# Splitting the attention product of a two-layer graph kernel into three fp32r passes

## The chip, the cores and the metric

The kernel runs on one core of a Trainium2 chip. The metric is the device time of one execution in microseconds (us); the median of several runs counts, lower is better. The engines are named as the profile names them: PE is TensorE (matmuls), PEld its weight loads, DVE is VectorE, ACT is ScalarE, POOL is GpSimd, SP issues DMAs. Each engine takes its instructions in the order in which they are written for it, and the engines meet only at semaphores.

## The reference

There are 64 graphs of 128 nodes; x has 256 features per node, adj is 128x128 per graph. A hypergraph convolution layer with residual and layer norm is followed by an attention layer with residual and layer norm:

```python
def _L1_gnn_ref(x, adj, Wq_w, Wq_b, Wk_w, Wk_b, Wv_w, Wv_b):
    query = jnp.einsum('bnd,od->bno', x, Wq_w) + Wq_b
    keyt = jnp.einsum('bnd,od->bno', x, Wk_w) + Wk_b
    value = jnp.einsum('bnd,od->bno', x, Wv_w) + Wv_b
    weight = jnp.einsum('bqd,bkd->bqk', query, keyt)
    weight = adj * jnp.exp(weight)
    weight = weight / jnp.sum(weight, axis=2, keepdims=True)
    return jnp.einsum('bqk,bkd->bqd', weight, value)
x = _layernorm(x + _L0_gnn_ref(x, adj, ...), axis=-1)
x = _layernorm(x + _L1_gnn_ref(x, adj, ...), axis=-1)
```

The last einsum is the attention product. Everything is float32.

## The kernel before

All work goes by pairs of graphs (G = 2), 32 pairs in all. It is a software pipeline written out by hand: in iteration k, PE works on pair k (adjacency, node matrix), pair k-1 (first convolution), pair k-2 (second convolution), pair k-3 (transposing x1, z, values, scores) and pair k-4 (attention). Each engine has a function `iteration` that lists its steps in the order in which it does them; a loop runs four iterations per lap of the program, and the first and last iterations are written out. Below, a "lap" is one iteration, one pair.

Around the change the order is as follows. PE: `sh` for graph 1 and graph 0 (line 403), `x1_transposed` (422), `attention` (465), `adj_transposed` (363), `out2` of graph 1 (lines 299 to 301), `out1` twice, `out2` of graph 0, `node_matrix`, `z_transposed`, `values`, `sx`, `scores`. ACT: `copy_values` (val, 622) at the end of an iteration, then in the next one `normalise_h` twice (583), `exponential` (e_mat, 631), `split_sx` (sx_hi, 569), `split_sh` of graph 1 (sh_hi, 590), `normalise_y` (642), `split_sh` of graph 0, `copy_adjT` (552), `split_x1T` (598). DVE: `score_bias` (r_bias, 860), moments, `node_weights`, `normalise_x1` (x, 844), `split_sx` (sx_lo, 804), `split_sh` of graph 1 (sh_lo, 827), `attention` (den_rec 866, y_pre 871), `incidence` (749 to 755), `split_sh` of graph 0, and so on. POOL: three small powers for the layer norms (981), then `weigh` (1042), which multiplies e_mat by adjT to give pT, then the residual work.

Most products run already as three passes of type fp32r: an operand is split in a rounded part (hi, written by an ACT copy that rounds) and a rest (lo, written by a DVE subtraction), and `three_passes` (lines 298 to 301) adds hi·hi, hi·lo and lo·hi in one PSUM bank. The attention product is one fp32 matmul per graph, with pT (128x128) stationary and val (128x258: 256 values, the score column D, and a column of ones at D+1 that sums the weights) moving:

```python
def attention(p):
    wait(pe, val_copied, p.number + 1)
    wait(pe, pT_ready, p.number + 1)
    for g in range(G):
        wait(pe, pre1_done[g], p.back(-FIRST_AHEAD).clamped + 1)
        last = pe.matmul(b_att[g][:, 0:D + 2], pT[:, g, :], val[:, g, :], start=True, stop=True)
    last.then_inc(att_done, 1)
```

`adj_transposed` waits for sx_lo, `out2` of graph 1 for sh_hi and sh_lo of graph 1.

Of the kernel before, what the change touches and what calls it, by code (L numbers as in the profile page):

```python
# [70 lines left out]
def build(nc, x, adj, w1, b1, gamma, beta, w2, b2, wq_w, wq_b, wk_w, wk_b, wv_w, wv_b, out):  # L71
# [31 lines left out]
    with ExitStack() as ctx:  # L103
# [74 lines left out]
        val = sb("val", [P, G, D + 2])  # L178
        r_bias = sb("r_bias", [P, G])
        e_mat = sb("e_mat", [P, G, C])  # L180
        pT = sb("pT", [P, G, C])
        den_rec = sb("den_rec", [P, G])
# [49 lines left out]
        val_copied, exp_done, y_ready = sem("val_copied"), sem("exp_done"), sem("y_ready")  # L232
# [64 lines left out]
        def _(pe):  # L297
# [140 lines left out]
            def values(p):  # L438
                if p.exists():
                    wait(pe, x1T_hi_ready, p.number + 1)  # L440
                    wait(pe, x1T_lo_ready, p.number + 1)
                    wait(pe, val_copied, p.back(1).number + 1)
# [46 lines left out]
            pe.wait_ge(consts_set, 4)  # L489
# [18 lines left out]
            pe.wait_ge(wvT_lo_ready, 4)  # L508
            over_pairs(pe, iteration, start=3)

        @block.scalar
        def _(act):
# [104 lines left out]
            def copy_values(p):  # L617
                if p.exists():
                    wait(act, att_done, p.back(1).number + 1)
                    wait(act, val_done, p.number + 1)  # L620
                    for g in range(G):
                        last = act.activation(val[:, g, 0:D + 1], b_val[g][:, 0:D + 1], ACT.Copy)  # L622
                    last.then_inc(val_copied, 1)

            def exponential(p):
                if p.exists():
# [6 lines left out]
                    last.then_inc(exp_done, 1)  # L633

# [52 lines left out]
            exponential(pair(PAIRS - 2))  # L687
            split_x1T(pair(PAIRS - 1))
# [8 lines left out]
        def _(dve):  # L697
# [33 lines left out]
            def split_wvT():  # L731
# [142 lines left out]
            def iteration(p):  # L874
# [218 lines left out]
```

## Time and profile before

| what | value |
|---|---|
| median of 3 runs | 492.51 us (490.18 to 492.52) |
| profiled execution, span from first to last instruction | 488.5 us |
| PE busy | 465.7 us, 95% of the span |
| DVE, ACT, POOL busy | 388.6, 289.9, 288.8 us (80%, 59%, 59%) |
| HBM traffic | 48 GB/s over the span |

Of the profiled execution only the span is listed; what lies around it, 1.7 to 4.0 us, is the difference from the runs. Busy time is not the whole tale: an engine that waits in the right place can be on the path that sets the end, and an engine that is 95% busy leaves room for little else. So the rows below go from the shares to one lap of the pipeline, where each start time can be compared with the end of what it waited for.

### The profile page before, as it was taken

The page shows a single profiled execution, that of the slowest core. Times are in us where ns is not written, and L with a number is a line of the kernel's source. Part 1 is how long each engine was busy: PE and PEld are TensorE (multiplying, and loading weights), DVE is VectorE, ACT ScalarE, POOL GpSimd, SP SyncE. Part 2 cuts the span into 40 slices and gives each one's busy share as a digit, 9 for nine tenths or more (in the row PEclk, how much of TensorE's full clock was granted, in tenths as well). Part 3 has the DMA queues.
Part 4 walks back from the last instruction along what each step waited for, and adds up shares of the span by engine and source line. Part 5 has one row for each costly group of instructions (what it writes and reads, how often), then busy time and mean ns, then how long its engine had stood idle before and what let it go on. Part 6 is the DMA issues. An engine that isn't in the chain of part 4 may idle for free.

```text
span 488.5 us, 11844 instructions
## 1 busy us (share of the span) xinstructions
PE 465.7 (95%) x3448; PEld 438.7 (90%) x3448; DVE 388.6 (80%) x1294; ACT 289.9 (59%) x618; POOL 288.8 (59%) x428
## 2 busy tenths in 40 slices
PE   5979999999999999999999999999999999999971
PEld 5769999999999999999999999999999999999870
DVE  3587888888888888888888888888888888887742
ACT  3445566765566667655665765556667655666642
POOL 2245565567566655666665567666655666676532
PEclk9999999999999999999999999999999999999995
DMA  7311011101112110111111101111110111100001
GB/s 231 114 33 34 3 54 55 36 22 54 56 56 56 54 54 17 36 54 54 54 54 54 30 24 54 54 54 54 54 54 22 31 55 45 45 23 23 23 22 44
DMA packets 29311, 23.71 MB, mean 49 GB/s; under 512 B 2784, under 2 KB 28896, under 8 KB 29280
## 3 DMA queue, kind: packets, MB, share of 16 engines
q1 hardware_dynamic: 28160, 23.34, 15.6%
q8 instruction: 14, 0.23, 0.2%
q10 hardware_dynamic: 1056, 0.00, 0.1%
q0 software_dynamic: 64, 0.00, 0.1%
q14 instruction: 17, 0.14, 0.1%
HBM read 14.95 MB, written 8.39 MB: 48 GB/s over the span
## 4 chain that ended last, share of the span: by engine, by line
PE 89%; DVE 1%; issue 1%; ACT 1%; POOL 0%; ACTq 0%; POOLq 0%; DVEq 0%
PE bank L299 18%; PE bank L300 18%; PE bank L301 18%; PE bank L403 12%; PE bank L465 6%; PE bank L455 5%; PE bank L382 5%; PE bank L422 3%; PE bank L373 3%; PE bank L363 1%; ACT h_norm L583 0%; DVE y_pre L871 0%; POOL ln_rstd L981 0%; DVE ln_stats L779 0%; ACT val L622 0%
## 5 line engine op out<-in xcount | busy, mean ns | idle before, releaser
L981 POOL TENSOR_TENSOR ln_rstd<-ln_ve,neg_half 128x2 f32<-128x2 f32 x96 | 70.0, 729 | 93.7 <-DVE ln_ve L797 93.7
L576 ACT ACTIVATE h_relu<-h_pre 128x512 f32<-128x512 f32 x64 | 40.5, 632 | 103.8 <-DVE h_pre L812 103.6
L299 PE MATMUL bank<-w2g_hi,sh_hi 128*128 128x256 f32 x256 | 74.7, 292 | 0.8 <-DVE sh_lo L827 0.7
L301 PE MATMUL bank<-w2g_hi,sh_lo 128*128 128x256 f32 x256 | 72.2, 282 | 0.0
L300 PE MATMUL bank<-w2g_lo,sh_hi 128*128 128x256 f32 x256 | 72.1, 281 | 0.0
L403 PE MATMUL bank<-s_mat,h_norm 128*128 128x128 f32 x512 | 63.1, 276 | 3.2 <-ACT h_norm L583 3.2
L403 PEld LDWEIGHTS bank<-s_mat,h_norm 128*128 128x128 f32 x512 | 59.7, 192 | 3.8 <-issue 2.9
L583 ACT ACTIVATE h_norm<-h_relu,ln_shift,ln_rstd 128x512 f32<-128x512 f32 x64 | 48.5, 810 | 6.7 <-DVE ln_shift L820 6.7
L966 POOL TENSOR_TENSOR hb<-adjT,zero_row 128x2 f32<-128x2 f32 x32 | 6.5, 202 | 75.7 <-ACT adjT L552 75.7
L299 PEld LDWEIGHTS bank<-w2g_hi,sh_hi 128*128 128x128 f32 x256 | 48.2, 188 | 3.0 <-issue 1.7
L299 PE MATMUL bank<-w1T_hi,sx_hi 128*128 128x512 f32 x128 | 50.9, 397 | 0.0
L300 PE MATMUL bank<-w1T_lo,sx_hi 128*128 128x512 f32 x128 | 50.7, 396 | 0.0
L301 PE MATMUL bank<-w1T_hi,sx_lo 128*128 128x512 f32 x128 | 50.6, 395 | 0.0
L300 PEld LDWEIGHTS bank<-w2g_lo,sh_hi 128*128 128x128 f32 x256 | 48.3, 189 | 1.3
L812 DVE SCALAR_TENSOR_TENSOR h_pre<-bank,dn,b_rows 128x512 f32<-128x512 f32 x64 | 47.6, 745 | 1.1 <-PE bank L301 1.1
L301 PEld LDWEIGHTS bank<-w2g_hi,sh_lo 128*128 128x128 f32 x256 | 48.2, 188 | 0.0
L613 ACT ACTIVATE zT<-bank,small 128x256 f32<-128x256 f32 x64 | 26.9, 472 | 33.5 <-PE bank L301 33.5
L827 DVE TENSOR_TENSOR sh_lo<-bank,sh_hi 128x512 fp32r<-128x512 f32 x64 | 43.8, 684 | 1.4 <-ACT sh_hi L590 1.4
L1008 POOL TENSOR_TENSOR resid<-x_in,beta_term 128x512 f32<-128x512 f32 x32 | 41.6, 1299 | 5.3 <-POOL beta_term L999 4.7
L779 DVE BATCH_NORM_STATS2 ln_stats<-h_relu 128x6 f32<-128x512 f32 x64 | 43.8, 684 | 0.5 <-ACT h_relu L576 0.4
L1035 POOL TENSOR_TENSOR x_bv<-x,bv_rows 128x512 f32<-128x512 f32 x32 | 41.3, 1289 | 3.1 <-DVE y_pre L871 3.1
L999 POOL TENSOR_TENSOR beta_term<-beta_term,b_half 128x512 f32<-128x512 f32 x32 | 41.4, 1294 | 0.0
(107 smaller groups left out, 1339.9 us busy)
## 6 DMA issues: line engine op xcount, KB each, us to landing
x_in<-in_x_dram SPq DMA_DIRECT2D x32, 256.0 KB, 2.9
out_dram<-y SPq DMA_DIRECT2D x32, 256.0 KB, 2.2
adj_in<-in_adj_dram SPq DMA_DIRECT2D x32, 128.0 KB, 2.6
w_nat<-in_L_gnn_W_dram SPq DMA_DIRECT2D x2, 512.0 KB, 5.1
b_rows<-in_L_gnn_b_dram SPq DMA_DIRECT2D x1, 256.0 KB, 7.7
wq_nat<-in_L_gnn_Wq_w_dram SPq DMA_DIRECT2D x1, 256.0 KB, 6.8
wk_nat<-in_L_gnn_Wk_w_dram SPq DMA_DIRECT2D x1, 256.0 KB, 8.1
wv_nat<-in_L_gnn_Wv_w_dram SPq DMA_DIRECT2D x1, 256.0 KB, 6.9
```

Source lines behind the costliest of these rows:

```text
L299: pe.matmul(psum, hi, r_hi, start=start, stop=False)
L300: pe.matmul(psum, hi, r_lo, start=False, stop=False)
L301: return pe.matmul(psum, lo, r_hi, start=False, stop=stop)
L403: last = pe.matmul(b_conv2[g][:, hc * C:(hc + 1) * C], h_norm[:, g, hc * P:(hc + 1) * P], s_mat[:, p.slot, g, 0:C], start=True, stop=True)
L583: act.activation(h_norm[:, g, :], h_relu[:, g, :], ACT.Identity, scale=ln1_rstd[:, g:g + 1], bias=ln1_shift[:, g:g + 1]).then_inc(h_ready[ ...
L779: dve.bn_stats(stats[:, g, :], src[:, g, :]).then_inc(stats_done[g], 1)
L812: dve.scalar_tensor_tensor(h_pre[:, g, :], b_out1[g][:, :], dn[:, p.slot, g:g + 1], b1_rows[:, :], ALU.mult, ALU.add).then_inc(pre1_done[g ...
L827: dve.tensor_tensor(sh_lo[:, g], b_conv2[g][:, :].rearrange("p (c n) -> p c n", c=HC), sh_hi[:, g].bitcast(F32), ALU.subtract).then_inc(sh ...
L981: pool.tensor_tensor(rstd[:, :], ve[:, :], neg_half[:, :], ALU.pow).then_inc(rstd_done, 1)
L999: pool.tensor_tensor(beta_term[:, :, :], beta_term[:, :, :], b2_half[:, :].unsqueeze(1).to_broadcast([P, G, D]), ALU.add).then_inc(beta_bi ...
L1008: pool.tensor_tensor(resid[:, p.slot], x_in[:, p.slot], beta_term[:, :, :], ALU.add).then_inc(resid_ready, 1)
L1035: pool.tensor_tensor(x1_bv[:, :, :], x1[:, :, :], bv_rows[:, :].unsqueeze(1).to_broadcast([P, G, D]), ALU.add).then_inc(x1_bv_ready, 1)
```

## The change

The attention product goes through `three_passes`. pT gets a rounded copy pT_hi (a new ACT copy, 128x256, that waits for POOL's pT) and a rest pT_lo (a new DVE subtraction, 128x256, that waits for pT_hi). val becomes val_hi (the same ACT copies, now 256 wide) and val_lo (two new DVE subtractions, 128x256, out of PSUM). The score column is read by `score_bias` straight from PSUM, in two instructions for one before. The columns of ones and zeros are set once. PE waits for the hi and lo parts of both operands; POOL's `weigh` waits for pT_lo of the pair before in place of its attention; `values` on PE waits for val_lo and r_bias of the pair before in place of val.

```diff
@@ PE
-                    wait(pe, val_copied, p.number + 1)
-                    wait(pe, pT_ready, p.number + 1)
+                    wait(pe, val_hi_ready, p.number + 1)
+                    wait(pe, val_lo_ready, p.number + 1)
+                    wait(pe, pT_hi_ready, p.number + 1)
+                    wait(pe, pT_lo_ready, p.number + 1)
                     for g in range(G):
                         wait(pe, pre1_done[g], p.back(-FIRST_AHEAD).clamped + 1)
-                        last = pe.matmul(b_att[g][:, 0:D + 2], pT[:, g, :], val[:, g, :], start=True, stop=True)
+                        last = three_passes(b_att[g][:, 0:D + 2], pT_hi[:, g, :], pT_lo[:, g, :],
+                                            val_hi[:, g, :], val_lo[:, g, :], True, True)
@@ ACT
-                        last = act.activation(val[:, g, 0:D + 1], b_val[g][:, 0:D + 1], ACT.Copy)
-                    last.then_inc(val_copied, 1)
+                        last = act.activation(val_hi[:, g, 0:D], b_val[g][:, 0:D], ACT.Copy)
+                    last.then_inc(val_hi_ready, 1)
...
+            def split_pT(p):
+                if p.exists():
+                    wait(act, att_done, p.back(1).number + 1)
+                    wait(act, pT_ready, p.number + 1)
+                    act.activation(pT_hi[:, :, :], pT[:, :, :], ACT.Copy).then_inc(pT_hi_ready, 1)
...
                 exponential(p.back(4))
+                split_pT(p.back(4))
                 split_sx(p.back(1))
@@ DVE
-                    wait(dve, val_copied, p.number + 1)
-                    dve.tensor_scalar(r_bias[:, :], val[:, :, D], bqbk, None, ALU.add).then_inc(r_ready, 1)
+                    wait(dve, val_hi_ready, p.number + 1)
+                    for g in range(G):
+                        last = dve.tensor_scalar(r_bias[:, g:g + 1], b_val[g][:, D:D + 1], bqbk, None, ALU.add)
+                    last.then_inc(r_ready, 1)
+
+            def split_values(p):
...
+                    for g in range(G):
+                        last = dve.tensor_tensor(val_lo[:, g, 0:D], b_val[g][:, 0:D], val_hi[:, g, 0:D].bitcast(F32),
+                                                 ALU.subtract)
+                    last.then_inc(val_lo_ready, 1)
+
+            def split_pT(p):
...
+                    wait(dve, pT_hi_ready, p.number + 1)
+                    dve.tensor_tensor(pT_lo[:, :, :], pT[:, :, :], pT_hi[:, :, :].bitcast(F32),
+                                      ALU.subtract).then_inc(pT_lo_ready, 1)
...
                 node_weights(p.back(1))
+                split_values(p.back(4))
                 normalise_x1(p.back(3))
+                split_pT(p.back(4))
                 split_sx(p.back(1))
@@ POOL
-                    wait(pool, att_done, p.back(1).number + 1)
+                    wait(pool, pT_lo_ready, p.back(1).number + 1)
```

On ACT, in an iteration of the steady part, before (each row is the line, the operation, what it writes and reads, its width, and what it waits for):

```order
L631 ACTIVATE e_mat<-bank,r_bias 128x128 [waits scores_done,r_ready,pT_ready]
L631 ACTIVATE e_mat<-bank,r_bias 128x128
L569 ACTIVATE sx_hi<-bank 128x512 [waits out1_done_g1,sx_done_g1,sx_done_g0,out1_done_g0]
L590 ACTIVATE sh_hi<-bank 128x512 [waits shT_done_g1,out2_done_g1]
L642 ACTIVATE y<-y_pre,ln_shift,ln_rstd 128x256 [waits shift3,rstd3]
```

and in the changed kernel, at the same place on ACT:

```order
L642 ACTIVATE e_mat<-bank,r_bias 128x128 [waits scores_done,r_ready,pT_ready]
L642 ACTIVATE e_mat<-bank,r_bias 128x128
L650 ACTIVATE pT_hi<-pT 128x256 [waits pT_ready,att_done]
L580 ACTIVATE sx_hi<-bank 128x512 [waits out1_done_g1,sx_done_g1,sx_done_g0,out1_done_g0]
L601 ACTIVATE sh_hi<-bank 128x512 [waits shT_done_g1,out2_done_g1]
L659 ACTIVATE y<-y_pre,ln_shift,ln_rstd 128x256 [waits shift3,rstd3]
```

The copy of pT now stands between the exponential and sx_hi, sh_hi and y, which follow it on ACT. On DVE, before:

```order
L767 SCALAR_TENSOR_TENSOR dn<-s_mat,dn_rec 128x2 [waits dn_inverted]
L844 TENSOR_SCALAR x<-u,ln_mv,ln_rstd 128x256 [waits rstd2,x1_bv_ready,x1T_done]
L844 TENSOR_SCALAR x<-u,ln_mv,ln_rstd 128x256
L804 TENSOR_TENSOR sx_lo<-bank,sx_hi 128x512 [waits sx_hi_ready,out1_done_g1,out1_done_g0]
L827 TENSOR_TENSOR sh_lo<-bank,sh_hi 128x512 [waits sh_hi_g1,out2_done_g1]
```

and in the changed kernel, at the same place on DVE:

```order
L790 SCALAR_TENSOR_TENSOR dn<-s_mat,dn_rec 128x2 [waits dn_inverted]
L892 TENSOR_TENSOR val_lo<-bank,val_hi 128x256 [waits val_hi_ready,att_done]
L892 TENSOR_TENSOR val_lo<-bank,val_hi 128x256
L867 TENSOR_SCALAR x<-u,ln_mv,ln_rstd 128x256 [waits rstd2,x1_bv_ready,x1T_done]
L867 TENSOR_SCALAR x<-u,ln_mv,ln_rstd 128x256
L900 TENSOR_TENSOR pT_lo<-pT,pT_hi 128x256 [waits pT_hi_ready,att_done]
L827 TENSOR_TENSOR sx_lo<-bank,sx_hi 128x512 [waits sx_hi_ready,out1_done_g1,out1_done_g0]
L850 TENSOR_TENSOR sh_lo<-bank,sh_hi 128x512 [waits sh_hi_g1,out2_done_g1]
```

val_lo stands ahead of the normalised x1, and pT_lo ahead of sx_lo and sh_lo.

## Rows read from the trace of the kernel before

**Rows 1.** The page: span, and busy time of each engine with its share.
```profile
span 488.5 us, 11844 instructions
...
PE 465.7 (95%) x3448; PEld 438.7 (90%) x3448; DVE 388.6 (80%) x1294; ACT 289.9 (59%) x618; POOL 288.8 (59%) x428
```

**Rows 2.** Busy time by stretch; behind the engines the granted clock, DMA share, GB/s.
```profile
35.00:40.00 5.00, 3.46 (x29) 3.29 (x29) 3.31 (x14) 4.03 (x7) 1.00 (x3) 1.00 0.00 0
...
200.00:250.00 50.00, 50.00 (x385) 47.80 (x384) 41.86 (x144) 32.33 (x71) 30.61 (x46) 1.00 0.12 39
...
480.00:485.00 5.00, 0.85 (x2) 0.12 (x1) 2.18 (x9) 0.25 (x1) 1.05 (x3) 0.50 0.15 52
```

**Rows 3.** Waits between 60 and 450 us: who for whom, total, times, longest.
```profile
DVE sx_lo L804 <- ACT sx_hi L569: 16.8, 28, 0.6
...
PEld bank L299 <- issue: 0.2, 1, 0.2
```

**Rows 4.** Timeline of PE: start, length, line, operands; first and last steady attention.
```profile
52.25 1.04 PE L465 MATMUL bank<-val,pT 128*128 128x258 f32 x4
...
446.02 1.04 PE L465 MATMUL bank<-val,pT 128*128 128x258 f32 x4
```

**Rows 5.** Timeline of PE within one lap, around its attention.
```profile
257.79 0.28 PE L299 MATMUL bank<-wvT_hi,x1T_hi 128*128 128x258 f32 x1
257.91 0.28 PE L300 MATMUL bank<-wvT_lo,x1T_hi 128*128 128x258 f32 x1
...
262.81 0.60 PE L422 MATMUL bank<-ident,x 128*128 128x128 f32 x4
263.24 1.04 PE L465 MATMUL bank<-val,pT 128*128 128x258 f32 x4
264.12 0.38 PE L363 MATMUL bank<-ident,adj_in 128*128 128x128 f32 x2
264.25 0.36 PE L299 MATMUL bank<-w2g_hi,sh_hi 128*128 128x256 f32 x1
```

**Rows 6.** Timelines of POOL, ACT and DVE in the same lap.
```profile
262.22 0.74 POOL L1042 TENSOR_TENSOR pT<-adjT,e_mat 128x256 f32<-128x256 f32 x1
...
261.95 0.61 ACT L569 ACTIVATE sx_hi<-bank 128x512 fp32r<-128x512 f32 x1
262.43 0.62 ACT L590 ACTIVATE sh_hi<-bank 128x512 fp32r<-128x512 f32 x1
...
268.63 0.63 ACT L576 ACTIVATE h_relu<-h_pre 128x512 f32<-128x512 f32 x1 [3.21 <-DVE h_pre L812]
269.16 0.58 ACT L605 ACTIVATE x1T<-bank 128x512 f32<-128x512 f32 x1
...
261.36 0.73 DVE L844 TENSOR_SCALAR x<-u,ln_mv,ln_rstd 128x256 f32<-128x256 f32 x2
262.69 0.69 DVE L804 TENSOR_TENSOR sx_lo<-bank,sx_hi 128x512 fp32r<-128x512 f32 x1 [0.60 <-ACT sx_hi L569]
263.30 0.68 DVE L827 TENSOR_TENSOR sh_lo<-bank,sh_hi 128x512 fp32r<-128x512 f32 x1
```

**Rows 7.** Groups by line and shape: busy us and mean ns of one.
```profile
L860 DVE TENSOR_SCALAR r_bias<-val,small 128x2 f32<-128x2 f32 x32 | 7.3, 229 | 18.0 <-ACT val L622 17.9
...
L715 DVE TENSOR_TENSOR w2g_lo<-w2g,w2g_hi 128x1024 fp32r<-128x1024 f32 x1 | 1.2, 1224 | 0.3 <-ACT w2g_hi L531 0.3
...
L531 ACT ACTIVATE w2g_hi<-w2g 128x1024 fp32r<-128x1024 f32 x1 | 1.0, 1048 | 0.0
```

**Rows 8.** Timeline of the last iterations: restarts after a wait, all engines.
```profile
461.77 0.68 DVE L827 TENSOR_TENSOR sh_lo<-bank,sh_hi 128x512 fp32r<-128x512 f32 x1
...
462.59 0.36 PE L299 MATMUL bank<-w2g_hi,sh_hi 128*128 128x256 f32 x1 [0.53 <-DVE sh_lo L827]
...
477.81 0.20 POOL L1028 TENSOR_TENSOR ln_shift<-ln_neg,ln_rstd 128x2 f32<-128x2 f32 x1
...
478.12 1.09 ACT L642 ACTIVATE y<-y_pre,ln_shift,ln_rstd 128x256 f32<-128x256 f32 x2 [0.81 <-POOL ln_shift L1028]
```

More of the change, by code:

```diff
@@ L177, in build @@
         zT = sb("zT", [P, DC, G, C])
-        val = sb("val", [P, G, D + 2])
+        val_hi = sb("val_hi", [P, G, D + 2], F32R)
+        val_lo = sb("val_lo", [P, G, D + 2], F32R)
+        one_zero = sb("one_zero", [P, 2])
         r_bias = sb("r_bias", [P, G])
@@ L181, in build @@
         pT = sb("pT", [P, G, C])
+        pT_hi = sb("pT_hi", [P, G, C], F32R)
+        pT_lo = sb("pT_lo", [P, G, C], F32R)
         den_rec = sb("den_rec", [P, G])
@@ L441, in values @@
                     wait(pe, x1T_lo_ready, p.number + 1)
-                    wait(pe, val_copied, p.back(1).number + 1)
+                    wait(pe, val_lo_ready, p.back(1).number + 1)
+                    wait(pe, r_ready, p.back(1).number + 1)
                     for g in range(G):
@@ L488, in _ @@
             w1_transposed()
-            pe.wait_ge(consts_set, 4)
+            pe.wait_ge(consts_set, 5)
             node_matrix(pair(0))
@@ L508, in _ @@
             pe.wait_ge(wvT_lo_ready, 4)
+            pe.wait_ge(val_ends_set, 2 * G)
             over_pairs(pe, iteration, start=3)
@@ L687, in _ @@
             exponential(pair(PAIRS - 2))
+            split_pT(pair(PAIRS - 2))
             split_x1T(pair(PAIRS - 1))
@@ L737, in split_wvT @@
                                   ALU.subtract).then_inc(wvT_lo_ready, 1)
-                dve.wait_ge(consts_set, 4)
+                dve.wait_ge(consts_set, 5)
                 for t in (wvT_hi, wvT_lo):
                     dve.tensor_copy(t[:, :, D + 1:D + 2], zero_row[:, :].unsqueeze(2)).then_inc(wvT_lo_ready, 1)
+                for g in range(G):
+                    dve.tensor_copy(val_hi[:, g, D:D + 2], one_zero[:, :]).then_inc(val_ends_set, 1)
+                for g in range(G):
+                    dve.tensor_copy(val_lo[:, g, D:D + 2], zero_row[:, :]).then_inc(val_ends_set, 1)
             def incidence(p):
@@ L858, in score_bias @@
                     wait(dve, exp_done, p.back(1).number + 1)
-                    wait(dve, val_copied, p.number + 1)
-                    dve.tensor_scalar(r_bias[:, :], val[:, :, D], bqbk, None, ALU.add).then_inc(r_ready, 1)
+                    wait(dve, val_hi_ready, p.number + 1)
+                    for g in range(G):
+                        last = dve.tensor_scalar(r_bias[:, g:g + 1], b_val[g][:, D:D + 1], bqbk, None, ALU.add)
+                    last.then_inc(r_ready, 1)
+            def split_values(p):
+                if p.exists():
+                    wait(dve, att_done, p.back(1).number + 1)
+                    wait(dve, val_hi_ready, p.number + 1)
+                    for g in range(G):
+                        last = dve.tensor_tensor(val_lo[:, g, 0:D], b_val[g][:, 0:D], val_hi[:, g, 0:D].bitcast(F32),
+                                                 ALU.subtract)
+                    last.then_inc(val_lo_ready, 1)
+            def split_pT(p):
+                if p.exists():
+                    wait(dve, att_done, p.back(1).number + 1)
+                    wait(dve, pT_hi_ready, p.number + 1)
+                    dve.tensor_tensor(pT_lo[:, :, :], pT[:, :, :], pT_hi[:, :, :].bitcast(F32),
+                                      ALU.subtract).then_inc(pT_lo_ready, 1)
             def attention(p):
@@ L940, in _ @@
             score_bias(pair(PAIRS - 2))
+            split_values(pair(PAIRS - 2))
             moments_can_start(pair(PAIRS - 3), ln3)
@@ L943, in _ @@
             split_x1T(pair(PAIRS - 1))
+            split_pT(pair(PAIRS - 2))
             attention(pair(PAIRS - 2))
@@ L955, in _ @@
             pool.memset(zero_row[:, :], 0.0).then_inc(consts_set, 1)
-            pool.memset(val[:, :, D + 1:D + 2], 1.0).then_inc(consts_set, 1)
+            pool.memset(one_zero[:, 0:1], 0.0).then_inc(consts_set, 1)
+            pool.memset(one_zero[:, 1:2], 1.0).then_inc(consts_set, 1)
             pool.memset(hb[:, :, C + 1:C + 2], 1.0).then_inc(consts_set, 1)
```

6 lines of the change are left out of this document (4 added, 2 removed).

## The prediction

> **What bounds the kernel now.** I read the page first, then the busy time by stretch, then the waits of the steady part, then one lap of the timeline, engine by engine. The page gives PE 95% of a span of 488.5 us, DVE 80%, ACT and POOL 59% each [rows 1]. A stretch out of the middle shows PE busy for the whole of its 50 us, at a granted clock of 1.00 [rows 2], and the list of waits from 60 to 450 us has no wait of PE at all beyond 0.2 us of one weight load [rows 3]. So in the steady part PE sets the pace: from the first attention at 52.25 us to the one at 446.02 us lie 28 laps, 393.77 / 28 = 14.06 us each [rows 4]. That says where time is lost if PE stops, and it says that a shorter PE step is worth its length, but only as long as PE does not have to wait.
>
> The second thing to see is how little slack there is ahead of the attention. In the lap shown POOL's pT starts at 262.22 us and takes 0.74, so it ends at 262.96 [rows 6]; PE comes to the attention at 263.24 [rows 5]. PE is 0.28 us behind pT. The out2 matmuls of graph 1, two steps later on PE, start at 264.25 [rows 5], and their last input, sh_lo, ends at 263.30 + 0.68 = 263.98 [rows 6]: 0.27 us of slack. Both slacks are what the change draws on.
>
> **The change part by part.**
>
> PE's own work. The attention takes PE from 263.24 to 264.12, 0.88 us for two graphs [rows 5]. Six fp32r passes replace it, each with a moving operand 258 wide, like those of the values step, where starts lie 0.12 us apart [rows 5]: 6 x 0.12 = 0.72. PE saves 0.16 us in a lap, if it is still the bound. The Trainium skill (FP8 and Floating Point Precision, section TensorE Precision Notes) says that a true FP32 matmul is four passes through the array; three for four would be 0.66 us, a saving of 0.22. The row for a pass of this very shape is nearer than a ratio, so 0.16 stands.
>
> The chain from pT to the attention. Two steps come in, one behind the other: ACT copies pT to pT_hi, and DVE subtracts to pT_lo. No row shows a copy from SBUF, 128x256, on ACT; I work it out from two others: h_relu, also read from SBUF, takes 0.63 us at 512 wide [rows 6], and w2g_hi takes 1.048 us at 1024 wide [rows 7], so 0.42 us for each 512 more, and 0.63 - 0.21 = 0.42 at 256. What it takes away from ACT's next instruction is less: h_relu holds back its successor for 0.53 us [rows 6], so at 256 wide 0.53 - 0.21 = 0.32. (Bounds for that: 0.21, the pure difference, and 0.55, half of the 1.09 us that two y of the same width take [rows 8].) The subtraction, in the same way: w2g_lo takes 1.224 us at 1024 [rows 7], sx_lo 0.69 at 512 [rows 6], so 0.42 at 256. Hand-overs: from POOL to ACT 0.11 us (ln_shift ends at 478.01, y starts at 478.12 [rows 8]), from ACT to DVE 0.13 us (sx_hi ends at 262.56, sx_lo starts at 262.69 [rows 6]), from DVE to PE 0.14 us (sh_lo ends at 462.45, PE restarts at 462.59 [rows 8]). Counted from the end of pT, PE can begin the attention at 0.11 + 0.42 + 0.13 + 0.42 + 0.14 = 1.22 us; before, it began at 0.28. PE waits 0.94 us in each lap. This cost is not covered by anything, since PE does its steps in order.
>
> What queues behind it on ACT and DVE. ACT used to go from e_mat straight to sx_hi at 261.95, which is before pT even starts [rows 6]. Now it first stands waiting for pT, and sx_hi, sh_hi, y and the rest stand behind that wait. From the end of pT: pT_hi starts at 0.11, sx_hi at 0.11 + 0.32 = 0.43 and ends at 1.04 (0.61 long), and sx_lo starts on DVE at 1.04 + 0.13 = 1.17 (pT_lo, from 0.66, is past by then). sx_lo holds DVE for 0.61 (262.69 to 263.30), so sh_lo starts at 1.78; sh_hi, at 0.43 + 0.48 + 0.62 + 0.13 = 1.66, is in time for it. sh_lo ends at 1.78 + 0.68 = 2.46, and PE can start out2 at 2.46 + 0.14 = 2.60 us after pT (all [rows 6] but the last hop). Before, out2 started at 264.25 - 262.96 = 1.29. So out2 comes 1.31 us later against pT. PE waits there a second time: attention from 1.22 to 1.94, then 0.22 for the two adjacency transposes, 2.16, then idle to 2.60. The 0.16 us that PE saves lies inside that second wait and is worth nothing.
>
> The rest. Score_bias is two instructions in place of one of 229 ns [rows 7], ahead of the last layer norm's moments, on which POOL's power ahead of pT waits; I take 0.03 us of delay for pT, between 0 and 0.14. The two val_lo are ahead of x on DVE; at half of sx_lo's width each holds it for 0.61 less half of w2g_lo's extra 0.53, 0.35 us: x moves from 261.36-262.09 [rows 6] to an end of 262.8, and PE's x1_transposed from 262.81 [rows 5] to about 262.94. That is hidden by the wait for pT_lo, which ends at 264.2; if that cover were gone it would cost the 0.13. val_hi is one column narrower than val: nothing. The new waits of `values` (val_lo and r_bias of the pair before) and of POOL's weigh (pT_lo of the pair before) are for things done most of a lap earlier: nothing. The constant columns are set once: nothing.
>
> What is late next? ACT is behind by 1.3 us at sx_hi, but has an idle gap of 3.21 us later in the lap, ahead of h_relu [rows 6]; adjT and x1T_hi fall in it. DVE is about 1.0 us late at incidence and 1.1 us late at the first convolution, while PE is 1.3 us late there, so DVE does not fall further behind. From out2 on, PE runs without a gap as before, so the next lap begins the same. One lap grows by 1.31 + 0.03 = 1.34 us, to 15.4.
>
> The sum. 29 attentions lie between 52.25 and 446.02 us, both counted [rows 4]: 29 x 1.34 = 38.9 us. The last three attentions, in a part of the program where PE waits anyway, pay the longer chain and get the shorter product: 0.94 - 0.16 = 0.8 each, 2.4 us. Together 41.3. The profiled execution spans 488.5 us; the median of the runs is 492.51, so 4.0 us lie around it (1.7 by the fastest run). 488.5 + 41.3 + 4.0 = 533.8, say 534 us.
>
> **The rivals.**
>
> *PE stays the bound and the kernel gains.* If pT_lo were ready within the 0.28 us that PE is behind pT today, each lap would be 0.16 us shorter: 492.5 - 30 x 0.16 = 487.7 us, faster by 1%. For it: PE is busy throughout, and its work does shrink. Against it: the new steps need 1.22 us by rows, over four times the slack, and a POOL-to-ACT and an ACT-to-DVE hand-over alone use up 0.24. The point at which it decides is 0.28 us from pT to pT_lo. 4%.
>
> *Only the attention is late.* If ACT and DVE reach sh_lo earlier than I add up, out2 follows the attention at once, and a lap grows by 0.94 - 0.16 + 0.03 = 0.8 us: 492.5 + 29 x 0.8 + 2.4 = 518. For it: the second wait is 0.44 us of a sum of eight terms. Against it: those terms are long and plain in the rows. 8%.
>
> *The delay goes on round the loop.* If adjT comes so late that incidence, the first convolution and with them h_norm are late for PE as well, PE waits a third time, ahead of sh. DVE has 41.86 us of work in 50 us, 11.8 us in a lap [rows 2], and gets about 1.1 us more (two val_lo, pT_lo), 12.9 of 15.4. For 1 us more per lap: 492.5 + 29 x 2.34 + 2.4 = 563 us. Against it: DVE's and ACT's delays at that place are below PE's. 6%.
>
> *The clock falls.* In the last stretches, where PE mostly waits, the granted clock is 0.50, the level of 1.2 GHz [rows 2]. If the new waits brought that about in every lap, PE's 14.06 us would take up to twice as long, and the kernel some 400 us longer, 900 us. Against it: from 35 to 40 us PE was busy for only 3.46 of 5 us, and the clock stayed at 1.00, 2.4 GHz [rows 2]; the new lap would keep PE busy for 13.9 of 15.4. The Trainium skill (TensorE: Matmul & The Clock Gate, section on HAM oscillation) warns of just this, a PE that goes cold between bursts; by that rule this change would be at risk, by the trace it is not yet. 1%.
>
> *The passes cost more than I think.* That three fp32r passes take as long as one fp32 product, so that the change does not do what it says, would not show: PE has 0.44 us to spare behind the attention. 2%, with the forecast's time.
>
> **How the numbers follow.** The forecast as added up has 79%, with the rival just named 81%; the gain 4%, the attention alone 8%, the longer delay 6%, the clock 1%. The forecast's own bounds: below, ACT's hold at 0.21 in place of 0.32, no delay by score_bias and hand-overs 0.03 shorter each give 1.34 - 0.11 - 0.03 - 0.09 = 1.11 us a lap, 527 us; above, 0.55 for 0.32, 0.14 for 0.03 and hand-overs 0.05 longer each give 1.34 + 0.23 + 0.11 + 0.15 = 1.83, 548 us. The range takes in the rival of the attention alone: 518 to 548. Left out are the gain, the longer delay and the clock, 11%, and what the forecast's bounds may miss, about 8%. A measurement of this kernel can tell about 0.5% from no change. Faster by more than that 0.04, within 0.01, slower 0.95.
>
> **What would show each step right or wrong.** On PE's timeline an idle time of about 0.9 us ahead of the attention, released by pT_lo, and one of about 0.4 us ahead of out2, released by sh_lo, in every steady lap; a lap of 15.4 us; attention starts 0.12 us apart. On ACT a wait of about 1 us for pT, behind e_mat; pT_hi 0.42 us, pT_lo 0.42 us long. POOL's pT starting at most 0.14 us later against val than before. The prediction is wrong if PE's first wait is released by something else, if out2 follows without a gap, if a third wait stands ahead of sh, or if the granted clock leaves 1.00 before the last iterations.

## The result and the profile after

| | before | changed |
|---|---|---|
| median | 491.78 us (4 runs, 490.18 to 492.52) | 538.17 us (4 runs, 537.02 to 538.42) |
| span of the profiled execution | 488.5 us | 536.6 us |
| one steady lap (28 laps, attention to attention) | 14.06 us | 15.48 us |

The ratio is 1.095, with a 95% interval from 1.092 to 1.099: the changed kernel is 46 us slower. The prediction said 534 us, 518 to 548.

The page of the changed kernel, against [rows 1]: span, busy time by engine, and the chain of work that ended last.

```profile
span 536.6 us, 12294 instructions
...
PE 484.5 (90%) x3512; PEld 446.8 (83%) x3512; DVE 443.5 (83%) x1426; ACT 299.4 (56%) x650; POOL 290.1 (54%) x429
...
PE 61%; ACT 13%; POOL 7%; issue 6%; DVE 5%; ACTq 1%; DVEq 0%; POOLq 0%
```

and the same chain in the kernel before:

```profile
PE 89%; DVE 1%; issue 1%; ACT 1%; POOL 0%; ACTq 0%; POOLq 0%; DVEq 0%
```

PE has fallen from 95% of the span to 90%, and the chain, which ran through PE for 89% of the span, now runs through ACT, POOL and DVE for a quarter of the time. Busy time by stretch says where, against [rows 2] (start and end, length, PE, PEld, DVE, ACT, POOL, granted clock, DMA share, GB/s):

```profile
35.00:40.00 5.00, 3.02 (x14) 3.05 (x15) 2.49 (x11) 2.60 (x4) 1.19 (x2) 0.57 0.00 0
...
200.00:250.00 50.00, 47.54 (x354) 43.98 (x353) 44.41 (x139) 29.48 (x64) 29.88 (x43) 1.00 0.14 39
```

In the middle PE is idle for 2.5 of 50 us where it had been busy throughout, at a clock of 1.00 as before (counted by starts, as below, it loses more: 1.42 of each 15.48). The first of the two rows is another matter: a clock of 0.57 for a moment at the start, to which I come back. The waits from 60 to 500 us, against [rows 3] (who for whom, total, times, longest):

```profile
ACT pT_hi L650 <- POOL pT L1088: 31.4, 28, 1.2
...
PE bank L305 <- DVE pT_lo L900: 12.5, 28, 1.0
...
PE bank L428 <- DVE x L867: 9.4, 28, 0.4
```

PE had no wait in this list; now it has two in each of 28 laps, one for pT_lo and one for x. A wait for sh_lo ahead of out2 does not stand in it. ACT stands 1.1 us a lap for pT. One lap of the timeline, in the order PE, POOL, ACT, DVE, against [rows 5, 6]:

```profile
268.96 1.95 PE L409 MATMUL bank<-s_mat,h_norm 128*128 128x128 f32 x16
271.25 0.66 PE L428 MATMUL bank<-ident,x 128*128 128x128 f32 x4 [0.34 <-DVE x L867]
272.34 0.36 PE L305 MATMUL bank<-val_hi,pT_hi 128*128 128x258 f32 x1 [0.43 <-DVE pT_lo L900]
272.54 0.28 PE L306 MATMUL bank<-val_lo,pT_hi 128*128 128x258 f32 x1
...
273.15 0.38 PE L369 MATMUL bank<-ident,adj_in 128*128 128x128 f32 x2
273.61 0.36 PE L305 MATMUL bank<-w2g_hi,sh_hi 128*128 128x256 f32 x1
...
270.22 0.82 POOL L1088 TENSOR_TENSOR pT<-adjT,e_mat 128x256 f32<-128x256 f32 x1
...
271.14 0.42 ACT L650 ACTIVATE pT_hi<-pT 128x256 fp32r<-128x256 f32 x1 [1.13 <-POOL pT L1088]
271.46 0.58 ACT L580 ACTIVATE sx_hi<-bank 128x512 fp32r<-128x512 f32 x1
...
269.39 0.76 DVE L892 TENSOR_TENSOR val_lo<-bank,val_hi 128x256 fp32r<-128x256 f32 x2
270.06 1.14 DVE L867 TENSOR_SCALAR x<-u,ln_mv,ln_rstd 128x256 f32<-128x256 f32 x2
271.66 0.43 DVE L900 TENSOR_TENSOR pT_lo<-pT,pT_hi 128x256 fp32r<-128x256 f32 x1 [0.46 <-ACT pT_hi L650]
272.17 0.69 DVE L827 TENSOR_TENSOR sx_lo<-bank,sx_hi 128x512 fp32r<-128x512 f32 x1
272.78 0.68 DVE L850 TENSOR_TENSOR sh_lo<-bank,sh_hi 128x512 fp32r<-128x512 f32 x1
```

and `sh` in the lap of [rows 5], from which the steps before are counted:

```profile
261.02 1.95 PE L403 MATMUL bank<-s_mat,h_norm 128*128 128x128 f32 x16
```

Read it from the end of pT, 270.22 + 0.82 = 271.04 us. The copy starts 0.10 later, the subtraction follows it, and PE begins the attention at 272.34, 1.30 us behind pT where it was 0.28. sh_lo ends at 273.46, and out2 starts at 273.61, 2.57 us behind pT where it was 1.29. So PE's steps drift apart. From `sh` (line 409) to x1_transposed it is 2.29 us, in place of 1.79 (261.02 to 262.81 in the lap of [rows 5]); to the attention another 1.09, in place of 0.43; to out2 another 1.27, in place of 1.01. That is 0.50 + 0.66 + 0.26 = 1.42 us, which is the whole of 15.48 - 14.06 (1.41 in the mean of 28 laps). The last part is PE's wait for sh_lo: from the adjacency to out2 it is 0.46 us (273.15 to 273.61) in place of 0.13. Starts are safer here than the idle times in brackets: those count from the modelled end of a matmul, which lies about 0.17 us behind the point where the next one could have started (x1_transposed "ends" at 263.41 in [rows 5], and the attention starts at 263.24).

The rest of the 48.1 us of span lies at both ends. The timeline of PE in the changed kernel, first and 29th attention and the last three, against [rows 4]:

```profile
55.89 0.36 PE L305 MATMUL bank<-val_hi,pT_hi 128*128 128x258 f32 x1 [0.69 <-DVE pT_lo L900]
...
489.24 0.36 PE L305 MATMUL bank<-val_hi,pT_hi 128*128 128x258 f32 x1 [0.96 <-DVE pT_lo L900]
...
504.54 0.36 PE L305 MATMUL bank<-val_hi,pT_hi 128*128 128x258 f32 x1 [1.50 <-DVE pT_lo L900]
...
517.23 0.55 PE L305 MATMUL bank<-val_hi,pT_hi 128*128 128x258 f32 x1 [2.53 <-DVE pT_lo L900]
...
527.37 0.55 PE L305 MATMUL bank<-val_hi,pT_hi 128*128 128x258 f32 x1 [4.02 <-DVE pT_lo L900]
```

and in the kernel before, the last three:

```profile
459.60 1.04 PE L465 MATMUL bank<-val,pT 128*128 128x258 f32 x4
...
469.91 1.11 PE L465 MATMUL bank<-val,pT 128*128 128x258 f32 x4 [0.21 <-issue]
...
478.79 2.06 PE L465 MATMUL bank<-val,pT 128*128 128x258 f32 x4 [2.71 <-issue]
```

The first attention is 3.64 us later (55.89 against 52.25), the 28 laps make 433.35 - 393.77 = 39.6, and from the 29th attention to the end it is 47.4 us in place of 42.5, 4.9 more. In the tail the three waits ahead of the attention grew by 1.50, 2.32 and 1.31 us.

### The profile page after: what moved, and what is told of

It reads as the page before. It is cut to its first block, busy times and chain, and to the rows that moved or that the text cites. A ratio compares the mean times of both kernels' runs of the same rounds, so it can differ in the third digit from the quotient of the medians.

```text
span 536.6 us, 12294 instructions
## 1 busy us (share of the span) xinstructions
PE 484.5 (90%) x3512; PEld 446.8 (83%) x3512; DVE 443.5 (83%) x1426; ACT 299.4 (56%) x650; POOL 290.1 (54%) x429
## 4 chain that ended last, share of the span: by engine, by line
PE 61%; ACT 13%; POOL 7%; issue 6%; DVE 5%; ACTq 1%; DVEq 0%; POOLq 0%
PE bank L305 21%; PE bank L307 18%; PE bank L306 18%; ACT h_norm L594 5%; POOL pT L1088 5%; ACT e_mat L642 3%; DVE pT_lo L900 3%; ACT val_hi L633 3%; ACT pT_hi L650 2%; PE bank L379 2%; PE bank L369 1%; POOL ln_rstd L1027 1%; PE bank L409 1%; POOL ln_shift L1074 1%; DVE r_bias L884 1%
## 5 line engine op out<-in xcount | busy, mean ns | idle before, releaser
L1027 POOL TENSOR_TENSOR ln_rstd<-ln_ve,neg_half 128x2 f32<-128x2 f32 x96 | 66.7, 695 | 102.0 <-DVE ln_ve L820 102.0
L409 PE MATMUL bank<-s_mat,h_norm 128*128 128x128 f32 x512 | 64.8, 281 | 3.2 <-ACT h_norm L594 3.2
L409 PEld LDWEIGHTS bank<-s_mat,h_norm 128*128 128x128 f32 x512 | 61.3, 196 | 3.9 <-issue 2.8
L1081 POOL TENSOR_TENSOR x_bv<-x,bv_rows 128x512 f32<-128x512 f32 x32 | 41.3, 1289 | 6.0 <-DVE y_pre L912 6.0
L1045 POOL TENSOR_TENSOR beta_term<-beta_term,b_half 128x512 f32<-128x512 f32 x32 | 41.3, 1291 | 0.0
```

The lines of the kernel that those rows point to most:

```text
L409: last = pe.matmul(b_conv2[g][:, hc * C:(hc + 1) * C], h_norm[:, g, hc * P:(hc + 1) * P], s_mat[:, p.slot, g, 0:C], start=True, stop=True)
L1027: pool.tensor_tensor(rstd[:, :], ve[:, :], neg_half[:, :], ALU.pow).then_inc(rstd_done, 1)
L1045: pool.tensor_tensor(beta_term[:, :, :], beta_term[:, :, :], b2_half[:, :].unsqueeze(1).to_broadcast([P, G, D]), ALU.add).then_inc(beta_bi ...
L1081: pool.tensor_tensor(x1_bv[:, :, :], x1[:, :, :], bv_rows[:, :].unsqueeze(1).to_broadcast([P, G, D]), ALU.add).then_inc(x1_bv_ready, 1)
```

## The experiments

All ratios are against the kernel before, run beside each, at a median of 491.4 to 491.7 us; a lap is the mean of the 28 laps behind the first attention. The theory: the lap is set by the way from pT over ACT and DVE to PE, and by what queues behind it; PE's own work and x no longer matter. The rivals: the passes cost, or val_lo's delay of x does.

**One pass in place of three.**

```diff
-                        last = three_passes(b_att[g][:, 0:D + 2], pT_hi[:, g, :], pT_lo[:, g, :],
-                                            val_hi[:, g, :], val_lo[:, g, :], True, True)
+                        last = pe.matmul(b_att[g][:, 0:D + 2], pT_hi[:, g, :], val_hi[:, g, :], start=True, stop=True)
```

> Leaves out two of the three passes of the attention product (hi x lo and lo x hi); the splitting on ACT and DVE and all waits stay, so only PE's own work shrinks, by 4 x 0.12 = 0.48 us in each lap. Theory (a lap is set by the chain pT, pT_hi, sx_hi, sx_lo, sh_lo to out2, and PE's work lies inside its waits): lap stays within 0.05 us of the changed kernel's 15.48, time 536 to 539, PE's wait ahead of out2 grows by about 0.5. Rival (PE's passes still set the pace): lap 15.0, time about 524.

535.91 us (536 to 539 expected), ratio 1.091 (1.086 to 1.095), lap 15.47. Two of three passes are gone and the lap is the same within 0.01 us. The timeline of PE in this kernel shows where the 0.5 us went:

```profile
255.71 0.48 PE L474 MATMUL bank<-val_hi,pT_hi 128*128 128x258 f32 x2 [0.43 <-DVE pT_lo L899]
256.38 0.41 PE L369 MATMUL bank<-ident,adj_in 128*128 128x128 f32 x2 [0.19 <-DVE sx_lo L826]
256.98 0.36 PE L305 MATMUL bank<-w2g_hi,sh_hi 128*128 128x256 f32 x1 [0.19 <-DVE sh_lo L849]
```

PE only comes earlier to the next two waits, for sx_lo and sh_lo. What DVE delivers sets the lap, not PE's passes.

**No hops: POOL writes pT rounded.** The copy on ACT and the subtraction on DVE go, val_lo stays ahead of x. This kernel leaves out the rest of pT, in whose place stands a tile of zeros, so it shows a price and is no replacement.

```diff
@@ PE
-                    wait(pe, pT_hi_ready, p.number + 1)
-                    wait(pe, pT_lo_ready, p.number + 1)
+                    wait(pe, pT_ready, p.number + 1)
@@ ACT
-                split_pT(p.back(4))
@@ DVE
+                dve.tensor_copy(pT_lo[:, :, :], zero_row[:, :].unsqueeze(2).to_broadcast([P, G, C])).then_inc(val_ends_set, 1)
...
-                split_pT(p.back(4))
@@ POOL
-                    wait(pool, pT_lo_ready, p.back(1).number + 1)
+                    wait(pool, att_done, p.back(1).number + 1)
...
-                    pool.tensor_tensor(pT[:, :, :], adjT[:, p.slot], e_mat[:, :, :], ALU.mult).then_inc(pT_ready, 1)
+                    pool.tensor_tensor(pT_hi[:, :, :], adjT[:, p.slot], e_mat[:, :, :], ALU.mult).then_inc(pT_ready, 1)
```

> POOL writes pT already rounded, and the rest of pT is left out (a constant zero tile takes its place in the third pass); so the two hops over ACT and DVE between pT and the attention are gone, while PE's three passes and the split of the values on DVE stay. Theory: the waits for pT_lo and sh_lo go; what is left is x, late by val_lo and slow beside POOL's pT (PE reaches x1_transposed at 3.81 us after val in place of 3.31), so a lap of about 14.4 to 14.5, time about 502 to 506. Rival (the hops are all that costs): lap 14.06 - 0.16 = 13.9, time about 487. Second rival (DVE's added load is what costs): lap above 15, time above 520.

503.35 us, ratio 1.024 (1.021 to 1.028), lap 14.45. The hops are worth 15.48 - 14.45 = 1.03 us a lap. What is left has one cause; the wait list of this kernel (60 to 480 us) has a single row for PE:

```profile
PE bank L428 <- DVE x L860: 9.6, 28, 0.4
```

**x ahead of val_lo, hops kept.**

```diff
-                split_values(p.back(4))
                 normalise_x1(p.back(3))
+                split_values(p.back(4))
                 split_pT(p.back(4))
```

> DVE normalises x1 before it forms val_lo; nothing else is changed. In the changed kernel the two x took 1.14 us where they took 0.73 before, beside POOL's pT, and PE waited 0.34 us for them. Theory: that wait lies ahead of the longer one for pT_lo and is covered; x takes 0.73 again, PE's wait ahead of x1_transposed goes and the one ahead of the attention grows by as much; lap within 0.1 us of 15.48, time 534 to 538. Rival (the late x is a cost of its own): lap 15.1, time about 527.

533.35 us, ratio 1.085 (1.081 to 1.090), lap 15.36, 0.12 less, a little more than the 0.1 I had allowed. The wait for x is gone and PE's wait for pT_lo has taken its place; waits of this kernel (60 to 480 us):

```profile
PE bank L305 <- DVE pT_lo L900: 23.9, 27, 1.0
```

That x was late cost at most 0.12 us while pT_lo was later. Most of what the lap did gain fits POOL: pT, ahead of the chain, takes 731 ns in the mean, in place of 822, now that x no longer runs beside it; that these 0.09 us are what the lap gained was not tested by itself.

**Both: no hops, and x ahead of val_lo.** (The two edits together.)

> As e2_pT_unsplit (the rest of pT left out, pT rounded by POOL, no hops over ACT and DVE), and besides x1 ahead of val_lo on DVE. What is left of the change on the path is PE's three passes for one product. Theory: no wait of PE in the steady part, lap 14.06 - 0.16 = 13.9, time about 486 to 489, 0.8% to 1% faster than before. Rival (DVE's extra val_lo still delays PE): lap 14.2 or more, slower than before.

492.26 us, ratio 1.000 (0.997 to 1.003, 10 runs), lap 14.00. No wait of PE is left in the steady part, and this is all that three passes for one fp32 product are worth on PE: 0.06 us a lap, 28 x 0.06 = 1.7 us, below what the measurement can tell. I had expected 0.16, and 486 to 489 us. The time of the profiled execution does not show the 1.7 us, because its first attention starts 3.2 us later than before (55.43 against 52.25), with a granted clock of 0.63 from 35 to 40 us. Against this kernel, the two delays can be priced each alone: val_lo ahead of x costs 14.45 - 14.00 = 0.45 us, the hops 15.36 - 14.00 = 1.36 us. Both together cost 1.48, not 1.81: they end at the same engine, and most of the earlier wait is hidden behind the later one.

**The copy of pT twice.** ACT makes a second copy, which nobody reads, ahead of the one that counts.

```diff
+                    act.activation(pT_two[:, p.slot % 2], pT[:, :, :], ACT.Copy)
                     act.activation(pT_hi[:, :, :], pT[:, :, :], ACT.Copy).then_inc(pT_hi_ready, 1)
```

> The changed kernel with ACT's copy of pT done twice, the first time into a tile that nobody reads; so 0.32 us more stand between pT and pT_hi, and ahead of sx_hi and sh_hi. Theory (every lap runs through this chain): lap 15.48 + 0.32 = 15.8, time about 547 to 549. Rival (ACT has idle time enough, the lap is set elsewhere): 538.

545.80 us, ratio 1.111 (1.106 to 1.115), lap 15.75. Each lap grows by 0.28 us. ACT's timeline in this kernel gives the hold of one copy, 275.16 - 274.83 = 0.33 us, against the 0.32 of the prediction:

```profile
274.83 0.42 ACT L651 ACTIVATE pT_two<-pT 128x256 fp32r<-128x256 f32 x1 [1.13 <-POOL pT L1090]
275.16 0.40 ACT L652 ACTIVATE pT_hi<-pT 128x256 fp32r<-128x256 f32 x1
```

So time added to this chain reaches the lap nearly in full: 0.28 of 0.33, a little less than the 0.32 and the 547 to 549 us that I had expected.

**sx and sh ahead of the copy.** From the kernel with x first, the two ACT copies that had queued behind pT_hi go ahead of it, and sx_lo ahead of pT_lo.

```diff
@@ ACT
-                split_pT(p.back(4))
                 split_sx(p.back(1))
                 split_sh(p.back(2), 1)
+                split_pT(p.back(4))
@@ DVE
-                split_pT(p.back(4))
                 split_sx(p.back(1))
+                split_pT(p.back(4))
                 split_sh(p.back(2), 1)
```

> As e3_x_first (x1 ahead of val_lo), and besides ACT does sx_hi and sh_hi ahead of pT_hi, and DVE sx_lo ahead of pT_lo; so nothing stands behind the wait for pT on ACT, and only sh_lo behind pT_lo on DVE. Theory: the second wait, ahead of out2, goes (about 0.2 us in e3_x_first), the one ahead of the attention stays; lap 15.34 - 0.2 = 15.1 to 15.2, time 527 to 530. Rival (what queues behind pT on ACT and DVE is the larger part): lap 14.7, time about 515. Rival (it costs nothing): 533.

525.08 us, ratio 1.069 (1.065 to 1.072), lap 15.03: the queueing was worth 15.36 - 15.03 = 0.33 us, more than the 0.2 that I had read off the waits, and the time is below the 527 to 530 expected. The timeline of this kernel, POOL, DVE and then PE:

```profile
262.70 0.73 POOL L1088 TENSOR_TENSOR pT<-adjT,e_mat 128x256 f32<-128x256 f32 x1
...
264.04 0.43 DVE L900 TENSOR_TENSOR pT_lo<-pT,pT_hi 128x256 fp32r<-128x256 f32 x1
...
264.72 0.36 PE L305 MATMUL bank<-val_hi,pT_hi 128*128 128x258 f32 x1 [0.89 <-DVE pT_lo L900]
...
265.53 0.38 PE L369 MATMUL bank<-ident,adj_in 128*128 128x128 f32 x2
265.67 0.37 PE L305 MATMUL bank<-w2g_hi,sh_hi 128*128 128x256 f32 x1
```

The wait ahead of the attention is all there (264.72 is 1.29 us behind the end of pT, 1.30 in the changed kernel), and out2 follows the adjacency after 0.14 us. The two costs of the prediction, the attention's own hops and what stands in line behind them, are thus two separate things, and this order removes the second alone. What stays, 15.03 - 14.00 = 1.03 us, is the hops ahead of the attention.

**The attention half a lap later.** The rest of the runs ask whether the hops can be hidden, with all of the work done. In the first try the attention moves on PE behind the node matrix, pT_hi behind sh_hi on ACT, val_lo and pT_lo behind sh_lo on DVE, and the result is taken in the next lap. The last layer norm's steps move back with it, and on POOL rstd_of_h goes ahead of the sum x_bv (`add_value_bias`).

```diff
@@ PE
-                attention(p.back(4))
                 adj_transposed(p)
...
                 node_matrix(p)
+                attention(p.back(4))
@@ ACT
-                split_pT(p.back(4))
                 split_sx(p.back(1))
                 split_sh(p.back(2), 1)
-                normalise_y(p.back(5))
+                split_pT(p.back(4))
...
                 split_x1T(p.back(3))
+                normalise_y(p.back(5))
@@ DVE
+                attention(p.back(5))
...
-                split_values(p.back(4))
                 normalise_x1(p.back(3))
-                split_pT(p.back(4))
                 split_sx(p.back(1))
                 split_sh(p.back(2), 1)
-                attention(p.back(4))
+                split_values(p.back(4))
+                split_pT(p.back(4))
@@ POOL
                 beta_term_scaled(p.back(2))
+                rstd_of_h(p.back(2))
                 add_value_bias(p.back(4))
-                rstd_of_h(p.back(2))
```

> The same split and three passes, but the steps stand elsewhere: PE does the attention after the node matrix, half a lap later; ACT copies pT_hi after sx_hi and sh_hi; DVE forms val_lo and pT_lo after sx_lo and sh_lo, and takes the attention's result at the start of the next lap. Theory (the cost of the change is the place of the hops in the lap, not the work): PE has no wait in the steady part, lap 14.06 - 0.16 = 13.9, time about 486 to 490. Rival (DVE, with about 13 us of work in a lap, cannot follow a lap of 13.9 in its fixed order): lap 14.3 to 14.8, time 500 to 515.

525.12 us, ratio 1.069 (1.065 to 1.072), lap 14.98. My theory missed by a whole microsecond a lap, and the time lies above the rival's 500 to 515 too. DVE's and POOL's timelines in this kernel show one reason that I had not thought of:

```profile
275.50 1.28 POOL L1081 TENSOR_TENSOR x_bv<-x,bv_rows 128x512 f32<-128x512 f32 x1 [0.38 <-DVE y_pre L912]
275.76 1.04 DVE L843 SCALAR_TENSOR_TENSOR ln_shift<-ln_mv,ln_rstd 128x2 f32<-128x2 f32 x1
```

A DVE instruction on two columns takes 1.04 us and ends when POOL's sum does (276.80 and 276.78). By line, this ln_shift took 161 ns in the mean before and 977 ns here. The edit itself put them side by side: ln_shift waits for rstd_of_h, and on POOL the long sum now follows rstd_of_h, where it used to come ahead of it.

**The same, POOL's long sums moved away.** x1_bv gets two buffers, and POOL's sums go where DVE does not need its short steps.

```diff
@@ POOL
                 beta_term_scaled(p.back(2))
-                rstd_of_h(p.back(2))
+                beta_term_biased(p.back(2))
                 add_value_bias(p.back(4))
+                rstd_of_h(p.back(2))
...
                 first_row(p)
-                beta_term_biased(p.back(2))
-                residual(p.back(2))
                 edge_weights(p)
+                residual(p.back(2))
```

> As e5_retimed, in which DVE's small steps ln_shift and be took 0.98 and 0.82 us (0.16 and 0.48 before), ending with POOL's long sums beside them; here those sums stand elsewhere on POOL (x1_bv gets two buffers and is formed at the start of the lap, beta_term ahead of it, resid behind hb). Theory (DVE had no idle time in e5_retimed, and those waits beside POOL are what it lost): DVE 14.95 - 0.8 - 0.6 or less, so PE is the bound again, lap 13.9 to 14.0, time 490 to 497 (the first iterations and the end are longer than before by the later attention). Rival (the waits are not due to POOL): ln_shift stays near 1 us and the lap near 14.95.

516.53 us, ratio 1.051 (1.048 to 1.053), lap 14.63. The groups by line of this kernel (busy us, mean ns):

```profile
L776 DVE TENSOR_SCALAR be<-count 128x2 f32<-128x2 f32 x32 | 5.4, 169 | 3.4
...
L843 DVE SCALAR_TENSOR_TENSOR ln_shift<-ln_mv,ln_rstd 128x2 f32<-128x2 f32 x32 | 5.2, 161 | 7.4 <-POOL ln_rstd L1027 4.6
```

The small DVE steps are short again (be was 823 ns in the run above, and 482 in the kernel before), so they were long because of the sums beside them, and the edits win 0.35 us a lap. The time still missed the 490 to 497 that I had expected. In the trace the lap is now held by the steps from the values to h_norm, e_mat, sx_hi, sx_lo and sh_lo up to out2, 259.98 to 264.61 us, about as long as before (259.50 to 264.25); the attention used to fill PE's time there, and no longer does. That reading was not tested by itself.

**The attention one whole lap later, in its old place.** val_hi, val_lo and x1_bv get two buffers; pT_hi and pT_lo are made late in the lap, behind everything that PE waits for; x goes ahead of val_lo.

```diff
-    LAG = 5
+    LAG = 6
@@ PE
                 x1_transposed(p.back(3))
-                attention(p.back(4))
+                attention(p.back(5))
@@ ACT
                 exponential(p.back(4))
-                split_pT(p.back(4))
                 split_sx(p.back(1))
...
                 split_x1T(p.back(3))
+                split_pT(p.back(4))
@@ DVE
-                split_values(p.back(4))
                 normalise_x1(p.back(3))
-                split_pT(p.back(4))
+                split_values(p.back(4))
                 split_sx(p.back(1))
                 split_sh(p.back(2), 1)
-                attention(p.back(4))
+                attention(p.back(5))
...
                 first_conv(p.back(1), 0)
+                split_pT(p.back(4))
```

> The same split and the same three passes, but PE does the attention of a pair one whole lap later, at the place in the lap where it did it before; pT_hi, pT_lo and val_lo then have a lap to become ready (two buffers for val_hi, val_lo and x1_bv; pT_hi and pT_lo behind x1T_hi and the first convolution, val_lo behind x1). Theory (in e5_retimed and f3_retimed_ports the chain from val over h_norm, e_mat, sx_hi, sx_lo and sh_lo to out2 stayed at 4.6 us, and PE missed the attention as work to fill it; the hops themselves cost only where they stand ahead of PE): no wait of PE in the steady part, lap 14.0 as in f4_unsplit_x_first, time 489 to 494, no difference from before that can be measured, although all of the change's work is done. Rival (DVE's and ACT's added work costs wherever it stands): lap above 14.5, time above 505.

497.03 us, ratio 1.012 (1.010 to 1.014), lap 14.03. PE's timeline in this kernel, with no wait in it:

```profile
264.86 0.60 PE L428 MATMUL bank<-ident,x 128*128 128x128 f32 x4
265.22 0.36 PE L305 MATMUL bank<-val_hi,pT_hi 128*128 128x258 f32 x1
265.42 0.28 PE L306 MATMUL bank<-val_lo,pT_hi 128*128 128x258 f32 x1
...
266.02 0.38 PE L369 MATMUL bank<-ident,adj_in 128*128 128x128 f32 x2
266.27 0.36 PE L305 MATMUL bank<-w2g_hi,sh_hi 128*128 128x256 f32 x1
```

That settles the cause from the other side: with both splits, all passes and every hop kept, but off the way to PE, the cost of 1.42 us a lap is gone. The time is still above the 489 to 494 that I had expected, and the interval, 1.010 to 1.014, lies above 1: what remains is a pipeline one lap longer, whose ends the expectation had put at nothing. The first attention starts 16.9 us later than before (69.16 against 52.25), and the end comes 10.3 us sooner behind the 28th (46.2 us in place of 56.5, since less is left to do there); with 0.8 us gained in the 27 laps between, the span is 5.8 us longer, 494.3. No version here beats the kernel before; what PE can save by the three passes is the 1.7 us above, 0.35%.

## Why the prediction was right, and where it was off

*The mechanism* is the predicted one. The 1.34 us a lap came out as 1.41, from the parts that were named. pT_hi takes 0.42 us and pT_lo 0.43 (0.42 each predicted); the attention starts 1.30 us behind pT (1.22; the last hand-over, from pT_lo's end at 272.09, is 0.25 in place of 0.14); out2 starts 2.57 us behind it (2.60); ACT waits 1.13 us (about 1). The rest of the difference is pT itself, which ends 2.08 us behind the start of `sh` in place of 1.94, 0.14 later where 0.03 was allowed, 0.08 of it because pT takes longer. The queueing behind pT_hi, 0.37 of the prediction (1.31 - 0.94), is 0.33 by itself in the run with sx first. POOL's pT starts 2.78 us behind the values, 2.72 before (at most 0.14 more predicted). Of the rivals, none came: PE did not stay the bound, out2 is held up a second time (by its start, 0.33 us, where about 0.4 was forecast; the list of waits does not show it), and no wait stands ahead of `sh`. But two of the signs that the prediction itself had set against it did come: PE's first wait in a lap is released by x and not by pT_lo, and the clock left 1.00 near the start.

*val_lo ahead of x* was half right. The price was mis-sized, and with it the order of PE's waits: x1_transposed is 0.50 us late against `sh`, not 0.13, so that PE's wait is split in two, 0.34 for x and 0.43 for pT_lo as the trace counts them, where one of 0.94 was forecast. The reason is not val_lo's length, which is as worked out (0.76 for two), but that x then falls beside POOL's pT and takes 1.14 us in place of 0.73. That it is covered by the wait for pT_lo held: with x in time again the lap is only 0.12 shorter. Without the wait for pT_lo behind it, it was not small: 14.45 - 14.00 = 0.45 us a lap, where the prediction had 0.13. What is not covered is the other direction of the same overlap, pT 0.82 long in place of 0.74.

*PE's own saving* was mis-sized: 0.06 us in place of 0.16, by the lap without hops. Six passes take 0.81 (272.34 to 273.15), not 0.72, because the first does not follow at 0.12 but at 0.20 (272.34 to 272.54). The step took its spacing from the middle of a row of passes. The four-to-three ratio of the Trainium skill (FP8 and Floating Point Precision, section TensorE Precision Notes) gave 0.66, further off. In the changed kernel neither shows, as the prediction said and the run with one pass confirms.

*The two ends* were mis-sized, and here luck helped: two errors partly cancelled, so that the forecast of 534 came nearer to 538 than its terms deserve. The last three attentions were put at 0.8 us each, as if PE waited there as in a lap; the waits grew by 1.3 to 2.3 us, and start and tail came to 3.64 + 4.88 = 8.5 us where 41.3 - 28 x 1.34 = 3.8 had been set aside. Some 2.3 of that is the clock at the start (below). On the other side stands the 4.0 us "around the span": the profiled run took 538.42 us with a span of 536.6, so only 1.8 lie around it. The other 2.2 were the difference between two executions, as 4.0 was taken from the median time and the span of a shorter run. From forecast to this run: 533.8 + 28 x 0.07 + 4.7 - 2.2 = 538.3 us.

*The clock.* The stretch from 35 to 40 us had 0.57, between the two levels of 1.2 and 2.4 GHz, where the kernel before had 1.00. The first 16 products of `sh` show it, in the kernel before, the changed one, and the one with x first:

```profile
36.45 2.02 PE L403 MATMUL bank<-s_mat,h_norm 128*128 128x128 f32 x16 [2.54 <-ACT h_norm L583]
```

```profile
36.98 3.75 PE L409 MATMUL bank<-s_mat,h_norm 128*128 128x128 f32 x16 [2.60 <-ACT h_norm L594]
```

```profile
36.73 2.02 PE L409 MATMUL bank<-s_mat,h_norm 128*128 128x128 f32 x16 [2.60 <-ACT h_norm L594]
```

From there to the next product of hb and hT it is 10.74 us in the changed kernel and 8.48 in the other two. "Leaves 1.00 before the last iterations" was a sign against the prediction, and so it counts as missed, at the start only. In the laps the clock stayed at 1.00 although PE waits twice in each, and the rival of a slow clock did not come; the warning of the Trainium skill (TensorE: Matmul & The Clock Gate, sections HAM oscillation and A second HAM failure mode, of a PE that idles between groups of matmuls) did not come true in them. The case of the first of these sections has waits that are longer than the work between them, which these laps do not have, so by it the risk was smaller than the prediction says. Whether the change causes the dip at the start was not settled. The kernel with x first, with all the new work and the same wait of 2.60 us, had 1.00 there, but the other eight experiments' profiles show a dip between 35 and 45 us too, also the one without hops and x first, whose laps have no wait. Of the kernel before only one profile is kept; its other runs have spans from 487.7 to 491.0 us at mean clocks from 0.990 down to 0.983, which fits a dip that comes and goes.

## What to carry to other kernels

In a software pipeline look first for how long each input of the busiest engine has been ready when it is taken: here 0.28 us of slack stood against three hand-overs and two steps, 1.2 us, and that alone told the sign. A step put into such a chain is paid twice, once by its consumer (1.03 us a lap here) and once by all that queues behind its wait on the engines it visits (0.33); delays that meet at one engine add up only in part (1.48 for 0.45 and 1.36). Hiding this chain took a whole lap: half a lap brought back 0.50 and, with POOL reordered, 0.85 us, a whole one all of the 1.42, and that is paid at the two ends of the pipeline.

## What the runs showed of the hardware that was not expected

**VectorE and GpSimd hold each other up.** The rows by line, first of the changed kernel and then of the last experiment (mean ns of one x):

```profile
L867 DVE TENSOR_SCALAR x<-u,ln_mv,ln_rstd 128x256 f32<-128x256 f32 x64 | 34.8, 587 | 0.7 <-POOL ln_rstd L1027 0.7
```

```profile
L870 DVE TENSOR_SCALAR x<-u,ln_mv,ln_rstd 128x256 f32<-128x256 f32 x64 | 23.6, 410 | 0.9 <-POOL ln_rstd L1032 0.9
```

The same instruction takes 587 ns where POOL's pT runs beside it and 410 ns where it doesn't (411 in the run with x first, which differs from the changed kernel in that order alone); ln_shift went from 161 to 977 ns beside a POOL sum of 1.28 us. POOL is slowed too, pT from 731 to 822 ns. The Trainium skill (GPSIMD Engine Reference, section Key points) states that GPSIMD shares its SBUF interfaces with VectorE, and that DVE instructions with two SBUF inputs or in a 2-port mode contend. For ln_shift, with two inputs in SBUF, the trace agrees; which of the two conditions x meets, no row shows. What matters for planning is the size: a DVE step of 0.16 us can last until the POOL instruction beside it ends, here 1.04 us.

**The first fp32r pass behind fp32 work** is followed after 0.20 us, the others after 0.12: 272.34 to 272.54 in the lap above, and the same behind the adjacency, 265.67 to 265.87 in the run with sx first. These 0.08 us weigh more in a short row of passes, such as two times three, than in a long one.
